# A binary convolution block: who scales the kept pairs in the second pass, and when

### Which function is being tuned?

```python
def block(x, w, b, gamma, beta):
    wc = clip(w - mean(w, axis=1), -1, 1)                 # over the input channels
    wq = sign(wc) * mean(abs(wc), axis=(1, 2, 3))
    y = conv3x3(sign(group_norm(x)), wq, padding=1) + b
    y = (y - mean(y, (0, 2, 3))) * rsqrt(var(y, (0, 2, 3)) + 1e-5)
    return x + relu(y * gamma + beta)
```

### What was edited?

The signs of the steps from the third on are taken in two pieces, one in group 1 of two steps before and one in group 0 of the step before. ScalarE keeps only the relus of the first kept pair. For the other five, GpSimd writes scale * y + shift into the stage, and VectorE takes the maximum with zero and adds in one instruction. The halves of the kept pairs stand beside other groups (`KEPT_AT`), and the loads of x are placed between GpSimd's scales.

```diff
+    KEPT_AT = {2 * n + half: (n, half) for n in range(3) for half in range(2)}
+    KEPT_AT.update({first + half: (n, half) for n, first in ((3, 7), (4, 9), (5, 12)) for half in range(2)})
...
 # SyncE
+            def store_kept(u):
+                n, half = KEPT_AT.get(u, (KEEPS, 0))
+                if n >= KEEPS or n >= 2 and half == 0:
+                    return
+                size = (parts_before(n + 1) - parts_before(n)) // 2
+                sp.wait_ge(added_kept, parts_before(n) + (half + 1) * size)
+                store("kept", n, out_pairs[2 * kept_index(n) + 1], kept_x(n), half * HALF if n < 2 else 0,
+                      (half + 1) * HALF)
...
 # GpSimd
-            for n in range(2, KEEPS):
+            def load_again(n):
                 done, pieces = list(stored_before.values())[n - 2]
                 pool.wait_ge(done, 16 * pieces)
-                if n >= 4:
-                    pool.wait_ge(added_kept, parts_before(n - 2) + 1)
-                pool.dma_start(kept_x(n), x_pairs[2 * kept_index(n) + 1]).then_inc(loaded_again[n % 2], 16)
+                pool.dma_start(kept_x(n), x_pairs[2 * kept_index(n) + 1]).then_inc(loaded_again[n - 2], 16)
+
+            def scale_kept(n, part):
+                if n == 1 and part == 0:
+                    pool.wait_ge(kept_relu, FIRST_PARTS)
+                slot = 0 if n == 1 else part
+                if n == 2 and part == 0:
+                    pool.wait_ge(added_kept, parts_before(2))
+                elif n > 2 or part > slot:
+                    pool.wait_ge(added_kept, parts_before(n) + part - (PARTS // 2 if n == 1 else PARTS) + 1)
+                nc.gpsimd.tensor_scalar(stage[:, slot, :], y_kept[:, kept_index(n), part * PART:(part + 1) * PART],
+                                        scale[:], shift[:], ALU.mult, ALU.add).then_inc(kept_scaled, 1)
+
+            pool.wait_ge(affine_ready, 1)
+            load_again(2)
+            scale_kept(1, 0)
+            scale_kept(1, 1)
+            load_again(3)
+            load_again(4)
+            for part in range(PARTS):
+                scale_kept(2, part)
+            load_again(5)
+            for n in range(3, KEEPS):
+                for part in range(PARTS):
+                    scale_kept(n, part)
...
 # ScalarE
+            def take_half(t, half):
+                pair, ends = step_pair(t), (0, HALF_ROWS + 1, H)
+                act.wait_ge(conv_done, quarters(PAIRS + t - 2, 1))
+                sign_rows(t % 2, x_of(pair), neg_total[:, pair:pair + 1], ends[half],
+                          ends[half + 1]).then_inc(half_of_signs, 1)
...
                     if g == 1 and t + 2 < STEPS:
-                        take_signs(PAIRS + t + 2, step_pair(t + 2))
-                    if t == 0 and g == 0:
-                        half_of_kept(0, 0)
-                    elif g == 0 and t <= KEEPS:
-                        half_of_kept(t - 1, 1)
-                    elif 0 < t < KEEPS:
-                        half_of_kept(t, 0)
+                        take_half(t + 2, 0)
+                    elif g == 0 and AGAIN <= t + 1 < STEPS:
+                        take_half(t + 1, 1)
+                    n, half = KEPT_AT.get(2 * t + g, (KEEPS, 0))
+                    if n == 0:
+                        half_of_kept(half)
...
 # VectorE
+            def cut_and_add_kept(q, part, scaled):
+                dve.wait_ge(kept_scaled, q + 1)
+                nc.vector.scalar_tensor_tensor(part, scaled, 0.0, part, ALU.max, ALU.add).then_inc(added_kept, 1)
...
-                    dve.wait_ge(loaded_again[n % 2], 8 * (n - n % 2))
+                    dve.wait_ge(loaded_again[n - 2], 16)
...
-                    add_kept(parts_before(n) + part, kept_x(n)[:, part * PART:(part + 1) * PART], stage[:, slot, :])
+                    some = kept_x(n)[:, part * PART:(part + 1) * PART]
+                    cut_and_add_kept(PARTS * (n - 1) + part, some, stage[:, slot, :])
...
                 swap_next(t, 0)
                 add_step(t, 0)
-                if t == 0:
-                    half_of_kept(0, 0)
-                elif t <= KEEPS:
-                    half_of_kept(t - 1, 1)
+                if 2 * t in KEPT_AT:
+                    half_of_kept(*KEPT_AT[2 * t])
                 swap_next(t, 1)
                 add_step(t, 1)
-                if 0 < t < KEEPS:
-                    half_of_kept(t, 0)
+                if 2 * t + 1 in KEPT_AT:
+                    half_of_kept(*KEPT_AT[2 * t + 1])
```

More of the change, by code:

```diff
@@ L140, in binary_conv_block @@
         res_loaded = sem("res_loaded")
-        loaded_again = [sem("loaded_again_0"), sem("loaded_again_1")]
+        loaded_again = [sem(f"loaded_again_{n}") for n in range(2, KEEPS)]
         ident_step = sem("ident_step")
@@ L156, in binary_conv_block @@
         signs_ready = sem("signs_ready")
+        half_of_signs = sem("half_of_signs")
         swapped_all = sem("swapped_all")
@@ L167, in binary_conv_block @@
         kept_relu = sem("kept_relu")
+        kept_scaled = sem("kept_scaled")
         added_kept = sem("added_kept")
@@ L256, in _ @@
                     store("step", t, target, source, 0, HALF)
-                if t == 0:
-                    sp.wait_ge(added_kept, FIRST_PARTS // 2)
-                    store("kept", 0, out_pairs[2 * kept_index(0) + 1], kept_x(0), 0, HALF)
+                store_kept(2 * t)
                 sp.wait_ge(banks_free[1], PAIRS + t + 1)
                 store("step", t, target, source, HALF if split else 0)
[L262 to L267, removed]
+                store_kept(2 * t + 1)
             for done, pieces in stored_before.values():
@@ L388, in relu_kept, with half_of_kept @@
                                      bias=shift[:], scale=scale[:]).then_inc(kept_relu, 1)
[L390 to L405, removed]
+            def half_of_kept(half):
+                for part in range(half * FIRST_PARTS // 2, (half + 1) * FIRST_PARTS // 2):
+                    if part >= FIRST_RING:
+                        act.wait_ge(added_kept, part - FIRST_RING + 1)
+                    relu_kept(0, part, FIRST_PART, first_stage[:, part % FIRST_RING, :])
             for t in range(STEPS):
@@ L642, in swap_next @@
                     return
-                dve.wait_ge(signs_ready, PAIRS + t + 2)
+                if t + 1 < AGAIN:
+                    dve.wait_ge(signs_ready, PAIRS + t + 2)
+                else:
+                    dve.wait_ge(half_of_signs, 2 * (t + 1 - AGAIN) + g + 1)
                 dve.wait_ge(conv_done, quarters(PAIRS + t, g))
```

### What did one profiled run look like?

The page is one execution under the profiler, slowest core; times in us unless marked ns, Lnnn a source line. Parts: engine busy times, 40 slices in busy tenths (PEclk is TensorE's granted clock), DMA queues, the critical chain, the costliest instruction groups (busy, mean ns, idle before and its releaser), DMA issues.

```text
span 214.3 us, 8221 instructions
## 1 busy us (share of the span) xinstructions
PE 171.7 (80%) x3770; PEld 116.9 (55%) x3770; DVE 176.4 (82%) x325; ACT 174.7 (82%) x127; POOL 33.6 (16%) x32
## 2 busy tenths in 40 slices
PE   0498998997989999999999959764966667678960
PEld 0245665555656666566666636543744456566640
DVE  2678689699997999979999887959898999995843
ACT  2587896996997999899444889999999999959560
POOL 1005756564643100000000000100000000000000
PEclk9999999999999999999999997998899999999995
DMA  6999999999999300000000027499999999999786
GB/s 199 425 382 394 408 364 334 361 361 417 394 375 338 130 5 3 5 3 3 3 3 3 3 105 316 142 308 426 425 433 428 419 432 421 429 424 421 293 349 255
DMA packets 6577, 58.61 MB, mean 273 GB/s; under 512 B 1168, under 2 KB 1168, under 8 KB 2576
## 3 DMA queue, kind: packets, MB, share of 16 engines
q1 hardware_dynamic: 5888, 51.53, 59.6%
q0 software_dynamic: 576, 6.42, 8.0%
q10 hardware_dynamic: 80, 0.15, 0.3%
HBM read 32.41 MB, written 25.69 MB: 271 GB/s over the span
## 4 chain that ended last, share of the span: by engine, by line
PE 35%; ACT 35%; DVE 23%; issue 4%; DMA 2%; DVEq 0%; ACTq 0%
PE ps L676 34%; ACT signs L304 14%; ACT ps L411 9%; DVE x_all L636 6%; ACT y_kept L387 5%; DVE swapped L465 3%; ACT x_all L321 3%; DVE stats_stage L534 2%; DVE swapped L466 2%; DVE stats_stage L535 2%; ACT y_kept L329 2%; DMA y_kept<-in_L_conv_w_dram 2%; DVE stats_stage L528 2%; DVE x_all L618 1%; ACT stats_stage L387 1%
## 5 line engine op out<-in xcount | busy, mean ns | idle before, releaser
L676 PE MATMUL ps<-signs,w_taps 64*64 64x392 bf16 x2592 | 166.8, 333 | 27.1 <-DVE x_all L636 21.3
L676 PEld LDWEIGHTS ps<-signs,w_taps 64*64 64x64 bf16 x2592 | 111.6, 108 | 77.2 <-issue 28.7
L676 PE MATMUL ps<-swapped,w_taps 64*64 64x392 bf16 x1152 | 104.4, 336 | 0.0
L304 ACT ACTIVATE signs<-x_all,neg_total 128x3136 bf16<-128x3136 f32 (+3 forms) x28 | 76.1, 2723 | 15.0 <-PE ps L676 10.2
L676 PEld LDWEIGHTS ps<-swapped,w_taps 64*64 64x64 bf16 x1152 | 62.8, 109 | 2.6 <-issue 1.1
L411 ACT ACTIVATE ps<-ps,shift,scale 128x784 f32<-128x784 f32 (+1 forms) x30 | 35.0, 1192 | 8.3 <-PE ps L676 7.0
L636 DVE TENSOR_TENSOR x_all<-x_all,ps 128x784 f32<-128x784 f32 (+1 forms) x30 | 36.5, 1242 | 5.6 <-ACT ps L411 4.9
L528 DVE BATCH_NORM_STATS2 stats_stage<-y_kept 128x6 f32<-128x448 f16 x42 | 23.3, 613 | 1.8 <-ACT y_kept L329 1.8
L534 DVE BATCH_NORM_STATS2 stats_stage<-ps 128x6 f32<-128x392 f32 x40 | 22.6, 564 | 2.4 <-PE ps L676 2.0
L321 ACT ACTIVATE x_all<-x_all 128x1456 f32<-128x1456 f32 (+2 forms) x15 | 22.7, 1513 | 0.0
L535 DVE BATCH_NORM_STATS2 stats_stage<-ps 128x6 f32<-128x392 f32 x40 | 22.2, 556 | 0.0
(11 more groups left out here) (59 smaller groups left out, 64.5 us busy)
## 6 DMA issues: line engine op xcount, KB each, us to landing
x_all<-in_x_dram SPq DMA_DIRECT2D x15, 1568.0 KB, 8.8
out_dram<-x_all SPq DMA_DIRECT2D x12, 1568.0 KB, 11.2
out_dram<-x_all SPq DMA_DIRECT2D x8, 784.0 KB, 4.7
x_all<-in_x_dram POOLq DMA_DIRECT2D x4, 1568.0 KB, 12.0
x_all<-in_x_dram SPq DMA_DIRECT2D x2, 784.0 KB, 5.8
y_kept<-in_L_conv_w_dram ACTq DMA_DIRECT2D x1, 144.0 KB, 2.6
y_kept<-in_L_conv_w_dram SPq DMA_DIRECT2D x1, 144.0 KB, 3.9
params<-in_L_conv_b_dram SPq DMA_DIRECT2D x2, 0.2 KB, 6.4
```

The costliest lines, as they stand in the source:

```text
L304: return nc.scalar.activation(signs[:, j, first + 1:end + 1, 1:W + 1], x_pair[:, first * W:end * W].rearrange("p (h w) -> p h w", w=W), AC ...
L676: return nc.tensor.matmul(ps[col:col + C, bank, 0:CHUNK], w_taps[row:row + C, tap, :], rows, start=(tap == 0), stop=(tap == TAPS * TAPS - 1))
```

### How fast was the old version?

| | before |
|---|---|
| device time, median | 216.18 us |
| device time of the profiled execution | 216.09 us |
| its span in the profile | 214.3 us |
| VectorE busy over the span | 176.4 us (82%) |
| ScalarE busy | 174.7 us (82%) |
| TensorE busy | 171.7 us (80%) |
| GpSimd busy | 33.6 us (16%) |
| first relu of the second pass (ScalarE) begins | 123.56 us |
| first addition of the second pass (VectorE) begins | 124.57 us |
| last addition of VectorE ends | 210.56 us |
| step additions, L636, 30 of them | 36.5 us |
| swap copies, L456 and L457, 36 of them | 7.2 and 7.1 us |
| additions of kept pairs of 1568 columns, L618, 10 of them | 17.9 us |
| additions of the first kept pair, 8 of 392 columns | about 0.52 us each |
| bytes moved in the second pass | 25.69 MB stored, 6.42 MB loaded again |

### What was predicted before the run?

The prediction took VectorE to set the pace after ScalarE's relief: 216.2 us, minus 5.5 for VectorE's shorter second pass, plus 10.3 for GpSimd's scales shutting VectorE out, gives 221.0 us, between 211 and 231.

### Did it help?

The edit cost 3.5% of the run time.

The changed kernel takes 224.78 us (median of 11 runs, 221.57 to 227.1) against 215.86 us (median of 10, 214.19 to 219.22) for the kernel before on the same chips. The ratio is 1.0347 with a 95% interval of 1.0294 to 1.04: slower by 3.5%. The ratio leaves out disturbed executions, so it is a little smaller than that of the two medians. The profiled execution took 223.24 us, with a span of 221.4 us.

A forecast was written before the change was run, and what follows sets the result against it.

The forecast's parts named there:

- the pace passes to VectorE: Second pass: ScalarE, busy all 12.00 us from 158 to 170, loses ten relus, 17 us; VectorE then sets the pace.
- VectorE's second pass shrinks from 86 to 80.5 us: From VectorE's first step addition to its last: 80.5 us instead of 86, so 5.5 us less, before GpSimd's cost.
- the kernel could take 210.7 us: Strongest other side: most scales fit beside VectorE's PSUM additions or waits, giving 210.7 us; faster by over 2%: chance 0.18.
- the saturated transfers would hardly let it undercut 210.7: Mid-pass: transfers, with DMA share already 1.00 between 158 and 170 us, hardly allow less than 210.7 us.
- 2 us for the reload of kept pair 2: VectorE's second pass: 2 us of idle time allowed because the second kept pair's reload is needed earlier.
- The two engines exclude each other, and that costs 10.3 us.: Second pass: GpSimd's scales and VectorE shut each other out; somewhat over half of 19 us of scales charged, 10.3 us.
- a scale released by an addition gets in between the two copies that follow: At VectorE's swaps: a freed stage slot lets GpSimd's next scale begin between two copies; the second waits it out.
- A scale of 1568 columns takes 1.9 us.: Each GpSimd scale, at half the two-input rate per column, was estimated at 1.9 us, ten times 19 us.

### Why was the prediction right on the time and wrong on the cause?

The forecast was 221.0 us, slower by 2.2%; measured were 224.78 us and a ratio of 1.0347 (1.0294 to 1.04). The direction and the range held. The cause it named did not.

The main cause of the measured outcome is the order of GpSimd's program. It issues the reloads and computes the scales in one sequence, and the reload of kept pair 4 (pairs and steps are counted from 0) waits until the store of step 1 has landed. That store was issued at 142.6 us and took 12.38 us. GpSimd stood for 12.63 us in front of this reload, with the two scales of pair 2 behind it, and VectorE, which came for them at 147.01 us, was idle for 10.60 us. With that one reload moved behind the two scales the kernel took 214.5 us, ratio 0.995 (0.9899 to 1.0): the whole loss was gone. With the scales cut to 64 columns and the order left alone it still took 219.87 us, ratio 1.0147 (1.0035 to 1.0259), with an idle time of 9.14 us at the same place; VectorE's second pass was 3.27 us shorter, so the length of the scales is a second and smaller part of the loss, as long as the order is left alone. With ScalarE scaling again and all else as changed it took 215.46 us, so neither the new places of the kept pairs nor the signs in two pieces were the cause. The Trainium skill puts the rule behind this in "DMA: Bandwidth & Descriptors", section "Anatomy of one DMA — SWDGE (gpsimd) path": a semaphore wait of a transfer is spent on the engine that issues it, before dispatch. The trace agrees, with 12.63 us in which GpSimd ran nothing.

Point by point:

- *ScalarE sets the pace before, and the pace passes to VectorE.* This held, outside the standstill. ScalarE's busy time fell from 174.7 to 161.0 us. In the changed kernel VectorE was busy 11.85 and 11.74 us of the 12 from 170 to 182 and from 182 to 194 us, ScalarE 10.36 and 8.74; in the kernel with the later reload VectorE was busy 11.80 us of the 12 from 158 to 170 us and ScalarE 6.59.
- *VectorE's second pass shrinks from 86 to 80.5 us where nothing else comes in its way, so the kernel could take 210.7 us.* The size of VectorE's own part was nearly right: with the later reload its pass took 84.39 us, of which 4.25 were lost where GpSimd's scales shut VectorE out (port waits below) and 1.13 in a wait for the first scale, which leaves 79.0. The 80.5 hold 2 us for a reload that never came due, so 78.5 is what compares with it. But 210.7 us was not reached by freeing VectorE. With the later reload and scales of 64 columns, which took away the standstill and the port waits, VectorE waited 3.17 us for a reload, its pass took 83.34 us and the kernel 213.06. The forecast said that the saturated transfers would hardly let it undercut 210.7; here a transfer took part of the gain before that.
- *2 us for the reload of kept pair 2 (the forecast's "second kept pair's reload"), which is needed earlier.* This is the step that failed. The wait at that pair was 10.60 us, and it wasn't for its own data: with only the order of GpSimd's program mended, VectorE went on at that pair without a wait. The forecast counted GpSimd's work and its port but never followed GpSimd's program in order, with each wait put where it stands. The trace of before gives part of the number, in the rows behind this list: step 1's additions end at 140.54 us, and stores of 1568 KB took 11.2 us to land (median; this one took 9.3). So the store lands between 149.8 and 151.7, and the reload's issue and a scale add some 2.5 us (155.00 to 157.54 in the changed kernel), while the change wants pair 2 when step 2's first additions are over, at 147.68. That is an estimate of 4.7 to 6.6 us of idle time, where 2 us were charged, and for another wait. The rest is that in the changed kernel step 1 ended 2.05 us later, its store took 12.38 us, and VectorE was there 0.67 us earlier.
- *The two engines exclude each other, and that costs 10.3 us.* The mechanism exists, but the size was far off in this kernel. Only one stretched instruction of VectorE is seen, a cut-and-add of 3.16 us instead of 1.79, which is 1.37 us. All swap copies of the second pass took 0.40 us. The forecast assumed that a scale released by an addition gets in between the two copies that follow. It came 0.07 us after the first copy began (139.96 and 140.03 us in the trace), and the scale was the one to lose: some 2.10 us instead of 1.65, seven times, in time that GpSimd had to spare. With the later reload the engines met twice and lost 4.25 us on VectorE's side. The Trainium skill, "SBUF — State Buffer", section "Who interferes with whom", says that a copy can enter a mode in which it contends with GpSimd for a port pair that the two share, that a VectorE instruction with two SBUF inputs contends with a GpSimd instruction that reads SBUF, and that whoever issues first has the pair for the whole instruction. The cut-and-adds of 3.16 and 2.83 us agree: each began while a scale ran and ended about 1.64 us after it. The copy of 3.61 us agrees in that it waited, but it had begun 0.08 us before the first of the two scales for which it waited, so the start times alone don't tell who loses.
- *A scale of 1568 columns takes 1.9 us.* The undisturbed one took 1.65 us, so GpSimd was not too slow.

The rows of the trace and the page of before on which the third point rests:

```profile
138.75 1.79 DVE L636 TENSOR_TENSOR x_all<-x_all,ps 128x1568 f32<-128x1568 f32 x1
...
145.83 1.85 DVE L636 TENSOR_TENSOR x_all<-x_all,ps 128x784 f32<-128x784 f32 x2
...
out_dram<-x_all SPq DMA_DIRECT2D x12, 1568.0 KB, 11.2
```

Two errors met: 10.3 us were charged for a cost of 1.4, and 2 for one of 10.6. That the time fell inside the range is luck and supports neither. How the 7.6 us by which VectorE's pass grew came about: 10.60 us of standstill, 1.37 us waiting for the first scale, which stood behind a reload in the same way, 1.37 us at the port, and 1.17 us just after the standstill, in all 14.5 us, against some 7 us that the change gave back. Of those, VectorE's idle times show 4.83 us of waits for ScalarE's relus of kept pairs, which are gone, 1.6 us less waiting for signs, and some 0.7 us less for TensorE and the step relus.

### What carries over to other kernels?

When an engine that issues transfers gets work to compute, write its program down in order with the time at which each wait ends, a store's wait being its issue plus its landing time from the page (here 12 us). A transfer that waits late must stand behind all work that is due earlier, or be issued by an engine with nothing behind it. And when a bottleneck engine is relieved, look at who is next behind it: here 13.7 us less busy time for ScalarE brought at best 0.8% (ratio 0.9922, 0.9875 to 0.997) once the order was mended. In the stretch from 158 to 170 us VectorE was then busy 11.80 us of 12 and the DMA share was 1.01. Scales of 64 columns, in the kernel with the later reload, took away 5.2 us of VectorE's waits for GpSimd; a wait of 3.17 us for a reload came up, and its pass became only 1.05 us shorter. That the saturated transfers are why this reload took 14.98 us is likely, but was not tested.

### What did the runs show of the hardware that was not expected?

After the standstill TensorE came back at the lower of its two clock levels, 1.2 GHz. From 147 to 157.6 us it was busy 3.47 us; it had stood idle for 13.10 us when it started again at 163.57. From 157.6 to 161 and from 161 to 166 us the granted clock was 0.50, and VectorE then waited 0.38 and 0.79 us for convolution and relu. From 166 to 170 us the clock was 0.96. A first and shorter drop, to 0.66 from 142 to 147 us, came before the standstill; TensorE had been busy 0.13 us of the 2 from 140 to 142.

A copy of VectorE waited for more than one instruction of GpSimd: in the kernel with the later reload, the copy at 155.84 us ended at 159.45, after both scales (155.92, together 3.27 us), which followed each other without a gap. GpSimd was still issuing a reload (155.35, 0.53 us) when that copy began; whether this is why the copy lost, where elsewhere the scale lost to a copy begun 0.07 us before it, is not shown. A scale of 64 columns still took 0.84 us where it started just after a copy, and 0.39 us where it did not.
